# A transformer pair of layers on one core: the orders of blocks and the PSUM banks laid out anew

## The chip, the cores and the metric

The kernel runs on one core of a Trainium2 chip. The metric is the device time of one execution in microseconds (us), lower is better. It is read in several runs; the median before the change is 1641.05 us. The engines are TensorE (PE, matmuls; PEld is its weight load), VectorE (DVE), ScalarE (ACT), GpSimd (POOL) and SyncE (SP, which issues the DMAs). Each takes its own instructions in order, and they meet at semaphores.

## The reference, cut to what matters

The input x is 64 sequences of 128 tokens by 256 channels, ctx is as large. Four layers follow, each with a layer norm in front and a residual behind:

```python
x = x + L0_xattn(layernorm(x), ctx, ctx)   # 16 heads of 16: q, k turned (xpos), q k^T * decay, @ v,
                                           # norm per head, * silu(x g_w^T + g_b), @ out_w^T + out_b
x = x + L0_ffn(layernorm(x))               # xr, xk = mix of token and token before;
                                           # sigmoid(xr W_r^T) * (relu(xk W_k^T)^2 W_v^T)
x = x + L1_xattn(layernorm(x), ctx, ctx)   # q, k, v with bias, softmax(q k^T / 4 + mask), @ v, @ Wo^T + bo
x = x + L1_ffn(layernorm(x))               # silu(x wg^T) * (x wu^T), hidden 768, @ wd^T, weights int * 1/127
```

## The kernel before

The 64 sequences go in 32 groups of two. A group passes through the stages a (first attention), b (first feed-forward), c (second attention) and d (second feed-forward). Each matrix product is made from a high and a low part of its operands: a block `X` multiplies the high part of the activations by the high and the low weights (eight matmuls of 128x256), and a block `X_lo` adds the low part times the high weights (four matmuls). Between them ACT rounds a result out of PSUM to its high part (`x_hi`, `y_hi`, `*_hi`), and DVE or POOL take the difference for the low part (`low`, `a_k_low`, `d_h_lo`, `b_k2_lo` and so on).

The loop is pipelined in software. Pass k works on four groups at once: n = k + 1 (its first products), u = k (stages a and the first half of b), j = k - 1 (second half of b, and c) and i = k - 2 (d). Passes run from k = -1 to 33; the loop proper has 29 passes, the rest stand ahead of it and behind it. The function `body` of each engine writes out by hand the order in which that engine takes its blocks in one pass: SP from line 356, PE from 848, ACT from 1166, DVE from 1501, POOL from 1765. This order is all that sets when work is done, beside the waits.

PSUM has eight banks. `BANK_ITEMS` (line 54) says which results live in which bank and in which order, each with its lag, the passes by which it trails group u. A matmul block waits until the result before its own in the same bank has been read (`r.free`, "drained"), and readers wait until it is written (`r.full`, "filled"). So a row of this table is also a rule on order.

The places that the prediction speaks of:
- `x3_T` (806), `c_x_T` (677), `a_y_T` (596), `a_o_T` (585): transposes by PE of rows that another engine has just written: POOL's normalised rows for d and c (`norm`, 1674, operations at 1685), DVE's gated rows (`a_yg`, 1385), and ACT's copy of the attention result (`osb`, 1048).
- `a_scores(u, s)` (551): 24 matmuls of 32 rows in three rounds of eight for the four banks a_score(4s) to a_score(4s + 3), the low rounds for s = 0 behind `a_k_low` (1347). `a_decay(u, s, g)` (1362) multiplies one bank by the decay mask; `a_attend(u, s)` (568) needs all four. The second set of `a_decay` waits for `a_attend(u, 0)`, whose operand it overwrites.
- `c_rough` (695), `c_max` (1435), `c_parts` (1441), `c_max_T` (720): a rough first score, its row maxima on DVE, and their transpose.
- `a_ssq` (1374), `a_gn` (1712), `a_y` (1378), `a_yg` (1385): the norm per head; `a_gn` is 15 small dependent operations on POOL.
- `b_mixed` (1416), `b_x2` (1423), `c_stats` (1488): DVE's end of stage b and the statistics for c's norm.
- `d_hidden(i, m)`, `d_th`, `d_h`, `d_h_hi`, `d_h_lo`, `d_down(i, m)`: the six parts of the last feed-forward. `h_hi` and `h_lo` have two halves, so part m waits until `d_down_lo` of part m - 2 is done.
- `d_x4` (1474), `store` (344), `c_xb` (1695): the end of d, the store of the result out of CD.xb, and the next residual, which overwrites CD.xb once the store has landed.

Of the kernel before, what the change touches and what calls it, by code (L numbers as in the profile page):

```python
# [139 lines left out]
def build(nc, io):  # L140
    ctx = ExitStack()
    with ctx:
# [178 lines left out]
        def _(sp):  # L321
# [74 lines left out]
        def _(pe):  # L396
# [451 lines left out]
            def body(k):  # L848
# [22 lines left out]
                if i is not None:  # L871
                    d_hidden_lo(i, 0)
# [70 lines left out]
                if u is not None:
                    c_v(u)
                    c_v_lo(u)
                if j is not None:
                    c_attend(j, 1)
                if n is not None:
                    ctx_T(n)
                    a_q(n)  # L950
                if j is not None:
                    c_o_T(j, 1)
# [940 lines left out]
```

## Time and profile before

| | |
|---|---|
| runs | 1633.97, 1641.05, 1642.22 us |
| the profiled execution | 1641.62 us, span 1639.4 us |
| PE busy | 1511.2 us (92%) |
| PEld busy | 1400.0 us (85%) |
| DVE busy | 1298.6 us (79%) |
| ACT busy | 940.7 us (57%) |
| POOL busy | 952.7 us (58%) |
| DMA | 20 GB/s over the span |

The profile is one execution. Times are counted from the start of its span. An engine's busy time counts its instructions; matmuls overlap in it, so how long a block of matmuls holds PE is read from the start of one block to the start of the next. A wait stands in brackets in the timeline, as the idle time and what ended it. L407 and L423 are the lines of the eight-matmul blocks, L414 and L430 of the four-matmul ones, L440 of the transposes, L454, L461 and L466 of the three rounds of scores, L581 of a_attend, L708 of c_rough's first matmuls.

### The profile page before, as it was taken

What the parts mean: (1) busy time and instruction counts of PE and PEld (TensorE: products, weight loads), DVE (VectorE), ACT (ScalarE), POOL (GpSimd) and SP (SyncE); (2) the same over time, 40 slices, a digit from 0 to 9 for tenths busy, and PEclk for the clock granted to TensorE, in tenths of its full rate; (3) what the DMA queues carried; (4) which work ended last, traced back from release to release, by engine and by line L of the source; (5) the groups of instructions that cost most, each with busy time, mean ns of one, the idle gap of its engine ahead of it and who ended that gap; (6) DMA issues with size and microseconds to landing.
All of it is one profiled execution on the core that took longest, in us unless ns stands there. A gap on an engine that the chain in (4) does not pass through costs nothing.

```text
span 1639.4 us, 51842 instructions
## 1 busy us (share of the span) xinstructions
PE 1511.2 (92%) x18178; PEld 1400.0 (85%) x18178; DVE 1298.6 (79%) x2764; ACT 940.7 (57%) x1817; POOL 952.7 (58%) x1651
## 2 busy tenths in 40 slices
PE   0478999999999999999999999999999999999986
PEld 0367998999999899999999999999899999989975
DVE  5367888888888888888888888888888888888863
ACT  3134665655566665556666555565655556666553
POOL 3345665656565566656655665665566666556542
PEclk9888999999999999999999999999999999999999
DMA  6000000000000000000000000000000000000000
GB/s 203 13 14 8 21 19 19 6 19 19 13 19 19 19 6 19 19 13 19 19 19 9 17 19 13 19 19 19 13 13 19 13 19 19 19 14 11 7 8 14
DMA packets 33197, 33.50 MB, mean 20 GB/s; under 512 B 2384, under 2 KB 32784, under 8 KB 33040
## 3 DMA queue, kind: packets, MB, share of 16 engines
q1 hardware_dynamic: 33168, 33.11, 6.5%
q8 instruction: 19, 0.31, 0.1%
q14 instruction: 10, 0.08, 0.0%
HBM read 24.71 MB, written 8.39 MB: 20 GB/s over the span
## 4 chain that ended last, share of the span: by engine, by line
PE 59%; POOL 17%; issue 9%; DVE 7%; ACT 5%; DMA 1%; POOLq 1%; SPq 0%; DVEq 0%; ACTq 0%
PE bank L407 12%; PE bank L423 8%; PE bank L440 7%; PE bank L414 5%; PE bank L430 4%; PE bank L581 4%; PE bank L775 4%; PE bank L836 3%; POOL cd_t L1685 3%; PE bank L454 3%; DVE ab_p L1381 2%; POOL gn_var L1728 2%; PE bank L844 2%; POOL ab_p L1705 2%; PE bank L475 2%
## 5 line engine op out<-in xcount | busy, mean ns | idle before, releaser
L1130 ACT ACTIVATE cd_p<-bank,kcols 128x512 f32<-128x512 f32 x256 | 188.8, 778 | 26.2 <-PE bank L757 26.2
L1367 DVE TENSOR_TENSOR ab_p<-bank,decay 128x512 f32<-128x512 f32 x256 | 159.0, 684 | 50.2 <-PE bank L581 35.6
L1710 POOL TENSOR_TENSOR cd_qk<-cd_qk,q_hi 128x512 f32<-128x512 f32 x32 | 41.6, 1299 | 218.9 <-ACT cd_qk L1102 218.9
L1438 DVE TENSOR_REDUCE mx<-bank 128x4 f32<-128x512 f32 x256 | 158.7, 683 | 12.3 <-PE bank L715 12.3
L1739 POOL TENSOR_TENSOR h_lo<-cd_t,h_hi 128x256 fp32r<-128x256 f32 x192 | 139.4, 740 | 31.7 <-ACT h_hi L1145 30.6
L1749 POOL TENSOR_TENSOR cd_k_lo<-ab_qk,cd_k_hi 128x512 fp32r<-128x512 f32 x32 | 41.6, 1300 | 150.3 <-ACT cd_k_hi L1079 150.3
L1470 DVE SCALAR_TENSOR_TENSOR cd_t<-cd_t,bank 128x256 f32<-128x256 f32 x192 | 79.9, 416 | 42.0 <-ACT cd_t L1138 36.0
L836 PE MATMUL bank<-d_down_hi,h_hi 128*128 128x256 f32 x384 | 106.6, 299 | 2.6 <-DVE mx L1438 1.5
L407 PE MATMUL bank<-cd_x_hi,d_gate_hi 128*128 128x256 f32 x384 | 106.2, 299 | 1.6 <-ACT cd_x_hi L1005 1.6
L407 PE MATMUL bank<-cd_x_hi,d_up_lo 128*128 128x256 f32 x384 | 100.7, 283 | 0.0
L407 PE MATMUL bank<-cd_x_hi,d_up_hi 128*128 128x256 f32 x384 | 100.5, 283 | 0.0
L836 PE MATMUL bank<-d_down_lo,h_hi 128*128 128x256 f32 x384 | 100.3, 282 | 0.0
L407 PE MATMUL bank<-cd_x_hi,d_gate_lo 128*128 128x256 f32 x384 | 100.0, 281 | 0.0
L1705 POOL TENSOR_TENSOR ab_p<-cd_p 128x512 f32<-128x512 f32 x64 | 83.8, 1309 | 15.0 <-DVE cd_p L1333 15.0
L1138 ACT ACTIVATE cd_t<-bank 128x256 f32<-128x256 f32 x192 | 72.2, 376 | 26.6 <-PE bank L414 26.4
L1472 DVE TENSOR_TENSOR cd_t<-bank,cd_t 128x256 f32<-128x256 f32 x192 | 81.5, 425 | 6.6
L414 PE MATMUL bank<-cd_x_lo,d_gate_hi 128*128 128x256 f32 x384 | 85.3, 303 | 0.0
L844 PE MATMUL bank<-d_down_hi,h_lo 128*128 128x256 f32 x384 | 84.6, 302 | 0.4
L1114 ACT ACTIVATE q_hi<-bank,bq 128x256 fp32r<-128x256 f32 x64 | 26.9, 471 | 98.6 <-PE bank L414 98.6
L1145 ACT ACTIVATE h_hi<-cd_t 128x256 fp32r<-128x256 f32 x192 | 76.5, 416 | 8.4 <-DVE cd_t L1472 8.4
L836 PEld LDWEIGHTS bank<-d_down_hi,h_hi 128*128 128x128 f32 x384 | 72.2, 188 | 9.8 <-issue 7.6
L407 PEld LDWEIGHTS bank<-cd_x_hi,d_gate_hi 128*128 128x128 f32 x384 | 72.6, 189 | 6.2 <-issue 2.1
(287 smaller groups left out, 5694.9 us busy)
## 6 DMA issues: line engine op xcount, KB each, us to landing
cin<-in_ctx SPq DMA_DIRECT2D x32, 256.0 KB, 2.7
xin<-in_x SPq DMA_DIRECT2D x32, 256.0 KB, 2.7
out_x<-cd_xb SPq DMA_DIRECT2D x32, 256.0 KB, 2.2
decay<-in_decay SPq DMA_DIRECT2D x1, 1024.0 KB, 7.0
bias<-in_bias SPq DMA_DIRECT2D x1, 512.0 KB, 4.0
ab_p<-in_sel SPq DMA_DIRECT2D x1, 512.0 KB, 4.9
cd_p<-in_d_gate SPq DMA_DIRECT2D x2, 256.0 KB, 2.9
cd_t<-in_d_up SPq DMA_DIRECT2D x2, 256.0 KB, 5.0
```

Of the source, the lines that this page charges most:

```text
L407: pe.matmul(bank[:, o * 256:(o + 1) * 256], w[:, c, col:col + P], x_hi[:, c, :], start=(o == 0 and c == 0 and w is W[n][0]), stop=False, s ...
L414: ins = pe.matmul(bank[:, o * 256:(o + 1) * 256], W[n][0][:, c, col:col + P], x_lo[:, c, :], start=False, stop=(c == NC - 1), skip_group_c ...
L423: pe.matmul(bank[:, s * D:(s + 1) * D], x_hi[:, c, s * P:(s + 1) * P], w[:, c, :], start=(s == 0 and c == 0 and w is W[n][0]), stop=False, ...
L440: ins = pe.transpose(bank[:, o:o + P], src[:, s * D + c * P:s * D + (c + 1) * P], ident[:])
L836: pe.matmul(acc[:, s * D:(s + 1) * D], h_hi[:, i % 2, s * P:(s + 1) * P], w, start=(i == 0 and s == 0 and w is w_hi), stop=False, skip_gro ...
L844: ins = pe.matmul(acc[:, s * D:(s + 1) * D], h_lo[:, i % 2, s * P:(s + 1) * P], w_hi, start=False, stop=(i == NHC - 1), skip_group_check=True)
L1130: act.activation(flat(CD.p[:, g]), bank[:], ACT.Exp, bias=kcols[:, s, 1:2], scale=kcols[:, s, 0:1]).then_inc(r.drained(f"c_score{4 * s + g ...
L1367: dve.tensor_tensor(AB.p[:, g].rearrange("k c a q -> k c (a q)"), bank[:].rearrange("k (c n) -> k c n", c=NC), decay[:].rearrange("k (c h) ...
L1438: dve.tensor_reduce(mx[:].rearrange("q (c g) s a -> q g s c a", g=4)[:, g, s], bank[:].rearrange("q (c a k) -> q c a k", c=NC, a=2), AX_X, ...
L1472: dve.tensor_tensor(CD.t1[:, half_], bank[:, 256:512], CD.t1[:, half_], ALU.mult).then_inc(r.drained(f"hidden{i}"), 1)
L1705: pool.tensor_tensor(rotated[i], products[2 * i], products[2 * i + 1], ALU.add).then_inc(S["a_qk"].sem, 1)
L1739: pool.tensor_tensor(h_lo[:, i % 2, :], CD.t1[:, half_], raw(h_hi[:, i % 2, :]), ALU.subtract).then_inc(S["d_h_lo"].sem, 1)
```

## The change

All instructions stay the same, but for one wait that is added. What changes is the order of the blocks in the bodies of all five engines, at which pass some of them stand, and the banks and their order. PE's blocks in one pass, before (from its start at b_mix) and after:

```
before: b_mix(j) _lo  a_k_T(u)  a_gate(u) _lo  x3_T(i)  a_v(u)  a_scores(u,0)  a_v_lo  d_hidden(i,0)  c_x_T(j)
  d_hidden_lo(0)  a_scores(u,1)  a_attend(u,0)  c_q(j) _lo  d_hidden(1) _lo  a_attend(u,1)  c_rough(j,0)  c_k(u)
  a_o_T(u)  d_down(0)  c_k_lo  c_rough(j,1)  d_hidden(2)  d_down_lo(0)  d_hidden_lo(2)  d_hidden(4)  d_hidden(3)
  d_down(1) _lo  c_max_T(j)  d_hidden_lo(3)  c_scores(j,0)+less_max  d_hidden_lo(4)  d_down(2)  a_y_T(u)
  d_hidden(5)  d_down_lo(2)  a_out(u) _lo  d_hidden_lo(5)  c_attend(j,0)  c_scores(j,1)+less_max  d_down(3)
  x_T(n)  d_down_lo(3)  d_down(4)  c_o_T(j,0)  d_down_lo(4)  d_down(5)  x1_T(u)  d_down_lo(5)  c_v(u) _lo
  c_attend(j,1)  ctx_T(n)  a_q(n)  c_o_T(j,1)  a_q_lo  b_key(u)  c_y_T(j)  b_key_lo  a_k(n) _lo  c_out(j) _lo
  a_q_T(n)  b_recept(u) _lo
after:  a_k_lo(u)  c_out(i)  a_v_lo(u)  c_out_lo  a_q_T(u)  b_recept(j) _lo  b_mix(j) _lo  a_k_T(u)  a_gate(u) _lo
  x3_T(i)  a_scores(u,0)  d_hidden(i,0)  c_x_T(j)  a_scores(u,1)  a_attend(u,0)  c_q(j) _lo  d_hidden_lo(0)
  d_hidden(1) _lo  a_attend(u,1)  c_rough(j,0)  a_o_T(u)  d_hidden(2)  c_rough(j,1)  d_hidden_lo(2)  c_k(u)
  d_down(0)  c_k_lo  d_hidden(3)  d_down_lo(0)  d_hidden(4)  d_down(1)  c_max_T(j)  d_hidden_lo(3)
  c_scores(j,0)+less_max  d_down_lo(1)  d_hidden_lo(4)  a_y_T(u)  d_down(2)  d_hidden(5) _lo  a_out(u) _lo
  d_down_lo(2)  c_attend(j,0)  c_scores(j,1)+less_max  c_o_T(j,0)  x_T(n)  d_down(3)  ctx_T(n)  c_v(u)  x1_T(u)
  d_down_lo(3)  c_attend(j,1)  c_v_lo  d_down(4)  a_q(n)  c_o_T(j,1)  d_down_lo(4)  d_down(5)  a_q_lo
  d_down_lo(5)  a_k(n)  c_y_T(j)  b_key(u) _lo  a_v(n)
```

The orders of the others after the change, one pass each:

```
DVE:  a_rotate(u,0)  low c_y(i)  c_values(j)  b_k2(j)  a_rotate(u,1)  residual(i)  d_stats(i)  a_qv_low(u)
  b_mixed(j)  b_x2(j)  c_stats(j)  a_k_low(u)  c_masks(j)  a_gate(u)  a_decay(u,0: 0,2,3,1)  low x3(i)  low c_x(j)
  a_decay(u,1: 0,1,2,3)  d_h(0)  d_h(1)  c_max(j,0: 3,2,0,1)  a_ssq(u)  c_max(j,1: 1,3,2,0)  c_parts(j)  d_h(2)
  a_sg  a_y  a_yg(u)  d_h(3)  first_stats(n)  low a_y(u)  d_h(4)  residual(u)  b_stats(u)  c_y(j,0)  d_h(5)
  low x(n)  b_shift(u)  c_y(j,1)  [wait c_v(n-1) filled]  low ctx(n)  d_x4(i)
ACT:  c_k_hi(j)  b_k2_hi(j)  values(u)  a_qv_high(u)  b_th(j)  c_kv(j)  a_k_hi(u)  x3_hi(i)  c_x_hi(j)  d_th(0)
  c_q_hi(j)  d_th(1)  osb a_o(u)  plus_bias c_q(j)  d_h_hi(0)  a_o(u)  a_sq(u)  d_h_hi(1)  d_th(2)  qv_high(j)
  qv_low(j)  c_k_biased(u)  a_th(u)  c_mT(j)  d_h_hi(2)  d_th(3)  c_exp(0: 0,1)  a_y_hi(u)  d_h_hi(3)  d_th(4)
  c_exp(0: 2,3)  d_th(5)  d_h_hi(4)  osb c_o0(j)  c_exp(1: 1,0,2,3)  x_hi(n)  b_xs(u)  osb c_o1(j)  d_h_hi(5)
  ctx_hi(n)  b_xk_hi(u)  b_xr_hi(u)  c_y_hi(j)  b_relu(u)
POOL: b_xr_lo(j)  a_rotated(u,0)  c_xb(i)  b_k2_lo(j)  a_rotated(u,1)  c_kcols(j)  norm d(i)  norm c(j)  a_xb(u)
  k_low c(j)  d_h_lo(0)  c_q_lo(j)  a_gn(u)  d_h_lo(1)  d_h_lo(2)  d_h_lo(3)  norm a(n)  d_h_lo(4)  norm b(u)
  d_h_lo(5)  b_xk_lo(u)
SP:   load_x(n)  mask(u)  load_ctx(n)  store(i)
```

The core of the diff: the banks, and the start of PE's, the end of DVE's and the start of POOL's body.

```diff
@@ -52,18 +52,16 @@
 
 
 BANK_ITEMS = {
-    "bank0": [["a_score0", 0], ["a_score4", 0], ["rough3", 1], ["rough6", 1], ["c_score1", 1], ["a_out", 0], ["x_T", -1],
-        ["c_y_T", 1], ["q_T", -1]],
-    "bank1": [["a_score2", 0], ["a_o", 0], ["hidden2", 2], ["c_score0", 1], ["hidden5", 2], ["c_o_T0", 1], ["c_o1", 1],
-        ["recept", 0]],
-    "bank2": [["gate", 0], ["c_x_T", 1], ["hidden1", 2], ["a_o_T", 0], ["rough4", 1], ["hidden4", 2], ["c_score4", 1],
-        ["c_v", 0], ["c_out", 1]],
-    "bank3": [["a_score3", 0], ["c_q", 1], ["rough5", 1], ["hidden3", 2], ["c_o0", 1], ["ctx_T", -1]],
-    "bank4": [["a_score1", 0], ["a_score7", 0], ["rough0", 1], ["rough7", 1], ["max_T", 1], ["a_y_T", 0], ["c_score7", 1]],
-    "bank5": [["k_T", 0], ["hidden0", 2], ["c_k", 0], ["c_score2", 1], ["c_score5", 1], ["c_o_T1", 1], ["k", -1]],
-    "bank6": [["v", 0], ["a_score6", 0], ["rough2", 1], ["d_acc", 2], ["key", 0]],
-    "bank7": [["mix", 1], ["x3_T", 2], ["a_score5", 0], ["rough1", 1], ["c_score3", 1], ["c_score6", 1], ["x1_T", 0],
-        ["q", -1]],
+    "bank0": [["x3_T", 2], ["c_q", 1], ["rough4", 1], ["c_score3", 1], ["c_score6", 1], ["c_o1", 1], ["c_y_T", 1]],
+    "bank1": [["q_T", 0], ["a_score2", 0], ["a_score4", 0], ["hidden1", 2], ["hidden2", 2], ["c_score2", 1], ["c_o0", 1],
+        ["c_o_T0", 1], ["c_v", 0]],
+    "bank2": [["mix", 1], ["a_score0", 0], ["a_score5", 0], ["rough2", 1], ["rough6", 1], ["max_T", 1], ["a_y_T", 0],
+        ["c_score5", 1], ["ctx_T", -1], ["v", -1]],
+    "bank3": [["c_x_T", 1], ["rough7", 1], ["c_score0", 1], ["hidden5", 2], ["x1_T", 0], ["k", -1]],
+    "bank4": [["a_score3", 0], ["a_score7", 0], ["rough3", 1], ["rough5", 1], ["hidden3", 2], ["c_score4", 1], ["q", -1]],
+    "bank5": [["k_T", 0], ["hidden0", 2], ["rough0", 1], ["c_k", 0], ["c_score1", 1], ["a_out", 0], ["x_T", -1], ["key", 0]],
+    "bank6": [["recept", 1], ["a_score1", 0], ["a_o", 0], ["a_o_T", 0], ["d_acc", 2]],
+    "bank7": [["c_out", 2], ["gate", 0], ["a_score6", 0], ["rough1", 1], ["hidden4", 2], ["c_score7", 1], ["c_o_T1", 1]],
 }
 
 def later(it):
...
@@ -851,7 +849,19 @@
                 u = group(k)
                 j = group(k - 1)
                 i = group(k - 2)
-                if j is not None:
+                if u is not None:
+                    a_k_lo(u)
+                if i is not None:
+                    c_out(i)
+                if u is not None:
+                    a_v_lo(u)
+                if i is not None:
+                    c_out_lo(i)
+                if u is not None:
+                    a_q_T(u)
+                if j is not None:
+                    b_recept(j)
+                    b_recept_lo(j)
                     b_mix(j)
                     b_mix_lo(j)
                 if u is not None:
@@ -861,15 +871,11 @@
                 if i is not None:
                     x3_T(i)
                 if u is not None:
-                    a_v(u)
                     a_scores(u, 0)
-                    a_v_lo(u)
                 if i is not None:
                     d_hidden(i, 0)
                 if j is not None:
                     c_x_T(j)
-                if i is not None:
-                    d_hidden_lo(i, 0)
...
-                if i is not None:
-                    d_x4(i)
                 if u is not None:
                     b_shift(u)
-                    c_values(u)
                 if j is not None:
                     c_y(j, 1)
                 if n is not None:
-                    a_rotate(n, 0)
+                    if lives(n - 1):
+                        dve.wait_ge(*r.full(n - 1, "c_v"))
                     low(n, "ctx_T", "a_c_hi", flat(c_lo), flat(c_hi))
-                if j is not None:
-                    low(j, "c_y_T", "c_y_hi", flat(CD.y[:, 1]), flat(CD.y[:, 0]))
-                if u is not None:
-                    dve.wait_ge(*S["b_xr"].after(u))
-                    b_k2(u)
+                if i is not None:
+                    d_x4(i)
...
                 i = group(k - 2)
                 if j is not None:
+                    b_xr_lo(j)
+                if u is not None:
+                    a_rotated(u, 0)
+                if i is not None:
+                    c_xb(i)
+                if j is not None:
+                    b_k2_lo(j)
+                if u is not None:
+                    a_rotated(u, 1)
+                if j is not None:
                     c_kcols(j)
-                    b_k2_lo(j)
-                if u is not None:
-                    a_rotated(u, 1)
                 if i is not None:
                     norm(D_norm, i, "d", CD.xb, CD.t1[:])
```

## Rows read from the trace of the kernel before

**Rows 1.** The page: busy time, share of the span and count; granted TensorE clock, tenths
```profile
PE 1511.2 (92%) x18178; PEld 1400.0 (85%) x18178; DVE 1298.6 (79%) x2764; ACT 940.7 (57%) x1817; POOL 952.7 (58%) x1651
...
PEclk9888999999999999999999999999999999999999
```

**Rows 2.** Waits of PE, 240 to 1440 us: total us, times, longest us
```profile
PE bank L440 <- POOL cd_t L1685: 16.2, 26, 0.6
PE bank L440 <- DVE ab_t L1388: 8.6, 24, 0.4
```

**Rows 3.** Windows, one stretch of steady state: length, busy us and count by engine
```profile
240.00:1440.00 1200.00, 1175.04 (x14283) 1093.37 (x14281) 1005.80 (x2147) 729.45 (x1412) 737.92 (x1288) 1.00 0.05 16
```

**Rows 4.** Timeline of PE, one period: start us, us, line, operands, count, [idle before]
```profile
842.36 0.63 PE L440 MATMUL bank<-ident,ab_t 128*128 128x128 f32 x4 [0.36 <-DVE ab_t L1388]
...
864.16 0.64 PE L430 MATMUL bank<-b_v_hi,ab_y 128*128 128x256 f32 x4
...
864.64 0.60 PE L440 MATMUL bank<-ident,ab_p 128*128 128x128 f32 x4
...
865.00 0.36 PE L423 MATMUL bank<-a_gate_hi,ab_x_hi 128*128 128x256 f32 x1
...
866.03 0.64 PE L430 MATMUL bank<-a_gate_hi,ab_x_lo 128*128 128x256 f32 x4
...
867.30 0.63 PE L440 MATMUL bank<-ident,cd_t 128*128 128x128 f32 x4 [0.64 <-POOL cd_t L1685]
...
869.15 0.41 PE L461 MATMUL bank<-ab_qv_hi,ab_k_lo 32*128 32x256 f32 x8
...
869.39 0.40 PE L466 MATMUL bank<-ab_qv_lo,ab_k_hi 32*128 32x256 f32 x8
...
869.72 0.74 PE L430 MATMUL bank<-a_v_hi,c_lo 128*128 128x256 f32 x4
...
870.30 0.28 PE L407 MATMUL bank<-cd_x_hi,d_gate_hi 128*128 128x256 f32 x1
...
871.26 0.60 PE L440 MATMUL bank<-ident,cd_qk 128*128 128x128 f32 x4
...
872.26 0.51 PE L454 MATMUL bank<-ab_qv_hi,ab_k_hi 32*128 32x256 f32 x8
...
873.17 1.08 PE L581 MATMUL bank<-ab_p,ab_v 128*32 128x128 f32 x32
...
877.22 1.08 PE L581 MATMUL bank<-ab_p,ab_v 128*32 128x128 f32 x32
...
878.24 0.39 PE L708 MATMUL bank<-mask_add,sel 32*128 32x512 bf16 x4
...
878.80 0.39 PE L407 MATMUL bank<-c_hi,c_k_hi 128*128 128x256 f32 x1
...
889.96 0.63 PE L440 MATMUL bank<-ident,ab_t 128*128 128x128 f32 x4 [0.36 <-DVE ab_t L1388]
```

**Rows 5.** Timeline of DVE, the same period
```profile
867.39 0.69 DVE L1350 TENSOR_TENSOR ab_k_lo<-bank,ab_k_hi 128x512 fp32r<-128x512 f32 x1
...
869.82 2.48 DVE L1367 TENSOR_TENSOR ab_p<-bank,decay 128x512 f32<-128x512 f32 x4 [0.45 <-PE bank L466]
...
878.97 2.49 DVE L1438 TENSOR_REDUCE mx<-bank 128x4 f32<-128x512 f32 x4 [0.34 <-PE bank L715]
...
881.79 0.69 DVE L1376 TENSOR_REDUCE ssq<-ab_p 128x32 f32<-128x512 f32 x1 [0.34 <-ACT ab_p L1060]
```

**Rows 6.** Timeline of ACT, the same period
```profile
878.37 0.60 ACT L1050 ACTIVATE ab_qk<-bank 128x512 f32<-128x512 f32 x1
```

**Rows 7.** Timeline of POOL, the same period
```profile
865.52 1.64 POOL L1685 TENSOR_SCALAR cd_t<-cd_xb,d_negmean,d_rstd 128x256 f32<-128x256 f32 x2 [0.22 <-POOL d_rstd L1681]
...
869.14 1.11 POOL L1685 TENSOR_SCALAR cd_qk<-x,cd_negmean,cd_rstd 128x256 f32<-128x256 f32 x2 [0.22 <-POOL cd_rstd L1681]
...
904.52 1.31 POOL L1698 TENSOR_TENSOR cd_xb<-x,bias 128x512 f32<-128x512 f32 x1
```

**Rows 8.** The page, DMA issues: operands, queue, count, KB, median us to landing
```profile
out_x<-cd_xb SPq DMA_DIRECT2D x32, 256.0 KB, 2.2
```

More of the change, by code:

```diff
@@ L879, in body @@
                 if i is not None:
+                    d_hidden_lo(i, 0)
                     d_hidden(i, 1)
@@ L886, in body @@
                 if u is not None:
+                    a_o_T(u)
+                if i is not None:
+                    d_hidden(i, 2)
+                if j is not None:
+                    c_rough(j, 1)
+                if i is not None:
+                    d_hidden_lo(i, 2)
+                if u is not None:
                     c_k(u)
-                    a_o_T(u)
                 if i is not None:
@@ L910, in body @@
                 if i is not None:
+                    d_down_lo(i, 1)
                     d_hidden_lo(i, 4)
-                    d_down(i, 2)
                 if u is not None:
@@ L915, in body @@
                 if i is not None:
+                    d_down(i, 2)
                     d_hidden(i, 5)
-                    d_down_lo(i, 2)
+                    d_hidden_lo(i, 5)
                 if u is not None:
@@ L921, in body @@
                 if i is not None:
-                    d_hidden_lo(i, 5)
+                    d_down_lo(i, 2)
                 if j is not None:
@@ L926, in body @@
                     c_less_max(j, 1)
+                    c_o_T(j, 0)
+                if n is not None:
+                    x_T(n)
                 if i is not None:
@@ L929, in body @@
                 if n is not None:
-                    x_T(n)
+                    ctx_T(n)
+                if u is not None:
+                    c_v(u)
+                    x1_T(u)
                 if i is not None:
                     d_down_lo(i, 3)
+                if j is not None:
+                    c_attend(j, 1)
+                if u is not None:
+                    c_v_lo(u)
+                if i is not None:
                     d_down(i, 4)
+                if n is not None:
+                    a_q(n)
                 if j is not None:
-                    c_o_T(j, 0)
+                    c_o_T(j, 1)
                 if i is not None:
@@ L938, in body @@
                     d_down(i, 5)
-                if u is not None:
-                    x1_T(u)
+                if n is not None:
+                    a_q_lo(n)
                 if i is not None:
                     d_down_lo(i, 5)
-                if u is not None:
-                    c_v(u)
-                    c_v_lo(u)
-                if j is not None:
-                    c_attend(j, 1)
-                if n is not None:
[L949 to L952, printed above, removed]
-                if n is not None:
-                    a_q_lo(n)
-                if u is not None:
-                    b_key(u)
+                if n is not None:
+                    a_k(n)
                 if j is not None:
@@ L959, in body @@
                 if u is not None:
+                    b_key(u)
                     b_key_lo(u)
                 if n is not None:
-                    a_k(n)
-                    a_k_lo(n)
-                if j is not None:
-                    c_out(j)
-                    c_out_lo(j)
-                if n is not None:
-                    a_q_T(n)
-                if u is not None:
-                    b_recept(u)
-                    b_recept_lo(u)
+                    a_v(n)
             pe.wait_ge(load, 16 * NLOAD)
@@ L1225, in body @@
                 if i is not None:
-                    d_h_hi(i, 3)
+                    d_th(i, 5)
                     d_h_hi(i, 4)
@@ L1229, in body @@
                     osb(j, "c_o0", CD.o_sb[0])
-                if i is not None:
-                    d_th(i, 5)
+                    c_exp(j, 1, 1)
+                    c_exp(j, 1, 0)
+                    c_exp(j, 1, 2)
+                    c_exp(j, 1, 3)
+                if n is not None:
+                    x_hi(n, "x_T", AB.x_hi, "a_x_hi")
+                if u is not None:
+                    b_xs(u)
                 if j is not None:
-                    c_exp(j, 1, 2)
-                    c_exp(j, 1, 0)
+                    osb(j, "c_o1", CD.o_sb[1])
                 if i is not None:
@@ L1507, in body @@
                 if u is not None:
+                    a_rotate(u, 0)
+                if i is not None:
+                    low(i, "c_y_T", "c_y_hi", flat(CD.y[:, 1]), flat(CD.y[:, 0]))
+                if j is not None:
+                    c_values(j)
+                    b_k2(j)
+                if u is not None:
                     a_rotate(u, 1)
@@ L1775, in body @@
                     a_rotated(u, 1)
+                if j is not None:
+                    c_kcols(j)
                 if i is not None:
@@ L1800, in body @@
                     b_xk_lo(u)
-                if j is not None:
-                    c_xb(j)
-                if n is not None:
-                    a_rotated(n, 0)
-                if u is not None:
-                    b_xr_lo(u)
             for i in range(0, NW, 2):
```

99 lines of the change are left out of this document (44 added, 55 removed).

## The prediction

> **What bounds the kernel now.** I read the page's busy shares first. TensorE (PE) is busy 92% of the span, VectorE (DVE) 79%, and the granted clock is at its upper level, 2.4 GHz, from the fifth of the 40 slices on [rows 1]. The windows then give one long stretch of steady state: of 1200 us PE is busy 1175.04, DVE 1005.80, ScalarE (ACT) and GpSimd (POOL) about 730 each [rows 3]. So PE sets the pace, and only its idle time and its own work can move the result. PE's waits in that stretch have two lines: 16.2 us in 26 waits at the transposes x3_T, for POOL's normalised rows, and 8.6 us in 24 waits at a_y_T, for DVE [rows 2]. Last I read PE's timeline. a_y_T starts at 842.36 and again at 889.96, so one pass of the loop takes 47.60 us [rows 4]. What a wait costs is more than its idle mark: the four matmuls of gate_lo start at 866.03 and such a block takes 0.48 (864.16 to 864.64), so x3_T could start at 866.51 and starts at 867.30. That is 0.79 lost for 0.64 marked. By the same excess a_y_T loses 0.51. PE's content is thus 47.60 - 0.79 - 0.51 = 46.30 us.
>
> **How I price the new order.** The new file has the same instructions. I cut one pass into four windows at the points where PE may have to wait, and ask of each how long its matmuls take and how long the other engines need; the longer one counts. A released matmul starts 0.14 us after its releaser's end (cd_t ends at 865.52 + 1.64 = 867.16, x3_T starts at 867.30) [rows 4, 7].
>
> **Window 1, mix_lo to a_attend(0).** Old: 864.16 to 873.17, 9.01 us [rows 4]. The change takes a_v, a_v_lo and d_hidden_lo(0) out, so PE reaches the scores sooner, while DVE's queue between them is the old one: b_mixed, b_x2, c_stats, then a_k_low.
> - PE needs, counted from mix_lo: 1.87 to gate_lo, 0.48 for it, 0.36 for x3_T (as 864.64 to 865.00) and 0.34 for the high quarter of scores(0) (0.91 of 872.26 to 873.17 less 0.57 of 869.15 to 869.72). It wants the low part at 3.05. a_k_low ends at 867.39 + 0.69 = 868.08, with the hand-over 868.22, which is mix_lo + 4.06 [rows 4, 5]. A new wait of 1.01. Any rest of the wait at x3_T vanishes in it: x3_T's own operand is late next, but by less.
> - Then 0.57 for the low part, 0.96 for d_hidden(0) (870.30 to 871.26) and 0.10 for the change of form (869.72 to 870.30 is 0.58 for a block of 0.48): PE wants c_x_T at 5.69. Its rows are normalised at 869.14 + 1.11 = 870.25, with the hand-over 6.23 after mix_lo. A wait of 0.54 [rows 4, 7].
> - After c_x_T (0.36) PE wants scores(1) at 6.59. The new banks put a_score4, 5 and 7 behind a_score2, 0 and 3, so three products with the decay must be read first, where two were. They start 0.43 after the last quarter of scores(0) (869.39, 869.82), so at 4.06 + 0.24 + 0.43 = 4.73; the third ends 1.20 + 0.69 later (2.48 for four), 6.76 with the hand-over [rows 4, 5]. A wait of 0.17.
> - a_attend(0) follows 0.91 later, at 7.67. The window changes by -1.34. Without the three waits PE's content would be 5.95, a change of -3.06; if the c normalisation takes 1.64 as d's does [rows 7] instead of 1.11, it is -0.81. I take -1.34, since the operations beside it on DVE are the ones that were beside it.
>
> **Window 2, a_attend(0) to a_attend(1).** d_hidden_lo(0) comes in, 0.48. The second four products wait for a_attend(0) as before and have their 4.05 us and more [rows 4]. +0.48.
>
> **Window 3, a_attend(1) to a_y_T.** Old: 877.22 to 889.96, 12.74 [rows 4]. d_down(2) leaves it. The chain of the gate's other side stays: rough(0) starts 1.02 after a_attend(1); the maxima start 0.73 later (878.97) and, four of them ahead of it in DVE's queue, a_ssq can start 2.45 on, so 3.18 after rough(0). From a_ssq at 881.79 to a_y_T at 889.96 it takes 8.17: POOL's Newton steps and two products [rows 4, 5]. That is 12.37. PE's content is 12.74 - 0.51 - 0.48 = 11.75. The change also takes c_k from between rough(0) and a_o_T. a_attend(1) takes 1.08, ACT starts 0.07 later and copies for 0.60 (877.22 + 1.08 to 878.37), so a_o_T can start 1.89 after a_attend(1), while PE is there at 1.02 + 0.56 = 1.58: a new wait of 0.31, inside the 12.37 [rows 4, 6]. The window changes by -0.37, of which the bounds are -0.99 (content alone) and 0. In POOL's queue d_h_lo(1) now stands behind the Newton steps, and d_th(3) and d_down_lo(1) wait for it; by the same rows it is ready when PE reaches d_down_lo(1), now behind scores. That slack is nearly zero, and I count nothing.
>
> **Window 4, a_y_T round to mix_lo.** Old: 21.80 (842.36 to 864.16) [rows 4]. In come a_v (0.96), a_v_lo and d_down(2) (0.48 each), 1.92. One change fewer from transposes to matmuls: a hi block behind transposes takes 1.03 (865.00 to 866.03) where the plain one takes 0.96, so -0.08 [rows 4]. +1.84, bounds 1.7 and 2.2. No wait in it: a_q_T, k_T, x_T, x1_T and c_y_T each have more matmuls ahead than before. c_out, recept, b_k2, c_values and a_rotate(0) only change sides of the loop's edge. DVE's new wait, for c_v, holds up the low part of ctx_T and behind it d_x4 and the next a_rotate; c_v_lo lies ahead of c_o_T(1), which the c_y before it waits for anyway, so it costs 0, and at most the 0.69 of one DVE operation if that order slipped. SP's queue has xin's load ahead of the mask and cin, all used much later in the pass, and they cost 0; without that cover a load late by an issue would cost under 0.5.
> The trace prices such changes of form one by one: 0.07 from transposes to plain matmuls, 0.10 from 32-row scores to plain ones [rows 4]. By that rule the 0.08 would not be saved, window 4 would be +1.92 and the result 2 us later; the rows show the 0.07, so I keep it.
>
> **The sum.** -1.34 + 0.48 - 0.37 + 1.84 = +0.61 us per pass. 29 passes run in the loop and two beside it are nearly full; I take 30: +18.3 us. Prologue and end keep their chains, 0 within 5 us. The profiled execution took 1641.62 (span 1639.4), the median of the runs is 1641.05: the forecast is 1660.
>
> **The rivals.**
> - *Faster: PE is never held.* If results come as early as PE wants them, both old waits go and only the content is left, 46.30: 1.30 less per pass, 39 us, 1603. For it: the old waits are real, and DVE, ACT and POOL are idle a fifth to two fifths of the time [rows 2, 3]. Against it: the three chains of window 1 are queues of dependent operations whose ends the rows show; it holds only if b_mixed to a_k_low and to c_x_T take 1 to 1.7 us less than now. From 0.6 us less per pass the sign turns.
> - *Balance.* The new waits are half of what I sum, as 0.6 us of the 1.7 in window 1 would do. Then 1641, within 8 us.
> - *Slower through the output store.* POOL's c_xb moves behind the next a_rotated(0) and ahead of b_k2_lo, a_rotated(1) and the d normalisation; it waits for the store that follows d_x4, now DVE's last operation of a pass. The store lands 2.2 us after issue [rows 8], which ends about where POOL arrives. Were it 2 us later, c_xb (1.31 [rows 7]) and all behind it would shift; about 0.9 us are spare ahead of d's normalisation, and the rest passes x3_T and outlasts the 1.01 wait by some 0.5: 15 us more, 1675.
>
> **Chances.** The forecast 0.50, with its own range 1648 to 1672 (0.4 us a pass either way, from the bounds of windows 1 and 4); balance 0.18; faster 0.17; the store 0.15. Within 0.5%, 8 us, is what a measurement can't tell from no change. Slower by more: nearly all of the forecast and the store, 0.63; same 0.20; faster 0.17. The range 1620 to 1685 leaves out most of the fast rival and the tail of the slow one.
>
> **What would show it.** Right: x3_T's wait shrinks or goes and PE waits at the low part of scores(0) for a_k_low (near 1 us, each pass), at c_x_T for POOL (0.5), at a_o_T for ACT (0.3) and still at a_y_T (0.3 to 0.5); pass 48.2; the content between waits about 45.8 to 46.3. Wrong: none of these on PE's list and a pass under 47.3; or c_xb waiting for the store by more than 1 us each pass.

## The result, and the profile after

The changed kernel takes 1681.81 us (median of 4 runs, 1678.84 to 1681.99), the kernel before beside it 1641.45. The ratio is 1.0252, with a 95% interval of 1.0225 to 1.028. It is slower, as forecast, but by 40 us where 18 to 19 were forecast, and above the 1648 to 1672 us that the forecast was given as its own range. The profiled execution has a span of 1679.9 us, 40.5 more than before.

The page after, busy times and granted clock, answers to [rows 1]:

```profile
PE 1528.4 (91%) x18178; PEld 1403.0 (84%) x18178; DVE 1328.1 (79%) x2764; ACT 953.2 (57%) x1817; POOL 976.3 (58%) x1651
...
PEclk9788999999999999999999999999999999999998
```

The 18178 matmuls are the same, and PE's busy time is 17 us more; how that is shared out between the matmuls themselves and the refilling behind a wait, this row doesn't tell. The granted clock stays at its upper level from the fifth slice to the last but one; only the last slice has 0.8 where it had 0.9. PE's waits from 240 to 1440 us (total, times, longest), and the window of that stretch, answer to [rows 2] and [rows 3]:

```profile
PE bank L438 <- DVE ab_t L1386: 19.1, 24, 0.8
PE bank L438 <- POOL cd_qk L1685: 8.8, 25, 0.4
PE bank L459 <- DVE ab_k_lo L1348: 7.8, 25, 0.3
PE bank L590 <- ACT ab_qk L1053: 6.1, 25, 0.2
```

```profile
240.00:1440.00 1200.00, 1155.12 (x13944) 1063.66 (x13943) 1005.11 (x2089) 717.97 (x1372) 735.83 (x1250) 1.00 0.05 16
```

The wait at x3_T is gone from this list, a_y_T's has more than doubled, and three new lines stand there, each once a pass: POOL's rows for c_x_T, a_k_low at the low part of scores(0), and ACT's copy for a_o_T. In 1200 us PE is busy for 1155.12 instead of 1175.04, and runs 13944 matmuls instead of 14283.

The timeline of PE after, one pass, from mix_lo over x3_T, the rounds of scores(0), c_x_T, scores(1), a_attend(0), a_attend(1), c_rough(0), a_o_T and a_y_T to the next mix_lo; it answers to [rows 4]:

```profile
834.91 0.65 PE L428 MATMUL bank<-b_v_hi,ab_y 128*128 128x256 f32 x4
...
837.54 0.63 PE L438 MATMUL bank<-ident,cd_t 128*128 128x128 f32 x4
...
838.10 0.51 PE L452 MATMUL bank<-ab_qv_hi,ab_k_hi 32*128 32x256 f32 x8
...
838.92 0.51 PE L459 MATMUL bank<-ab_qv_hi,ab_k_lo 32*128 32x256 f32 x8 [0.31 <-DVE ab_k_lo L1348]
...
841.17 0.63 PE L438 MATMUL bank<-ident,cd_qk 128*128 128x128 f32 x4 [0.35 <-POOL cd_qk L1685]
...
841.73 0.51 PE L452 MATMUL bank<-ab_qv_hi,ab_k_hi 32*128 32x256 f32 x8
...
842.64 1.08 PE L579 MATMUL bank<-ab_p,ab_v 128*32 128x128 f32 x32
...
847.18 1.08 PE L579 MATMUL bank<-ab_p,ab_v 128*32 128x128 f32 x32
...
848.19 0.40 PE L706 MATMUL bank<-mask_add,sel 32*128 32x512 bf16 x4
...
849.07 0.63 PE L590 MATMUL bank<-ident,ab_qk 128*128 128x128 f32 x4 [0.25 <-ACT ab_qk L1053]
...
860.03 0.63 PE L438 MATMUL bank<-ident,ab_t 128*128 128x128 f32 x4 [0.80 <-DVE ab_t L1386]
...
883.75 0.65 PE L428 MATMUL bank<-b_v_hi,ab_y 128*128 128x256 f32 x4
```

One pass takes 883.75 - 834.91 = 48.84 us instead of 47.60. Cut into the windows of the prediction:

| window | before | forecast | after |
|---|---|---|---|
| 1, mix_lo to a_attend(0) | 9.01 | 7.67 | 7.73 |
| 2, a_attend(0) to a_attend(1) | 4.05 | 4.53 | 4.54 |
| 3, a_attend(1) to a_y_T | 12.74 | 12.37 | 12.85 |
| 4, a_y_T to mix_lo | 21.80 | 23.64 | 23.72 |
| a pass | 47.60 | 48.21 | 48.84 |

Three windows came out within 0.08 us. Window 3 is 0.48 longer than forecast, three quarters of what a pass misses. DVE after, from a_ssq over a_y (`gn_rstd`) to a_yg, answers to [rows 5]:

```profile
851.35 0.67 DVE L1374 TENSOR_REDUCE ssq<-ab_p 128x32 f32<-128x512 f32 x1
...
857.53 1.20 DVE L1379 TENSOR_TENSOR ab_p<-ab_t,gn_rstd 128x512 f32<-128x512 f32 x1 [0.81 <-POOL gn_rstd L1732]
...
858.77 1.11 DVE L1386 TENSOR_TENSOR ab_t<-ab_p 128x512 f32<-128x512 f32 x1
```

POOL after: a_rotated(0), c_xb, the slow Newton step, and the two d_h_lo, answer to [rows 7]:

```profile
828.19 1.30 POOL L1705 TENSOR_TENSOR ab_p<-cd_p 128x512 f32<-128x512 f32 x1 [1.31 <-DVE cd_p L1331]
...
829.44 1.31 POOL L1698 TENSOR_TENSOR cd_xb<-x,bias 128x512 f32<-128x512 f32 x1
...
856.07 0.76 POOL L1728 TENSOR_TENSOR gn_var<-gn_sq,gn_neg_half 128x32 f32<-128x32 f32 x1
...
857.46 1.88 POOL L1739 TENSOR_TENSOR h_lo<-cd_t,h_hi 128x256 fp32r<-128x256 f32 x2
```

From a_ssq at 851.35 to a_y_T at 860.03 it is 8.68 us, where the forecast took over 8.17 from the trace before. The last step of it, a_yg, takes 1.11 us. POOL runs d_h_lo(1) and d_h_lo(2) in that time. d_h_lo(2) stood there already; d_h_lo(1) is what the new order has put behind a_gn. They take 1.88 for two where one takes about 0.73. The same two lines of DVE over 25 passes before, and 24 after (count, busy us, mean ns, idle before):

```profile
L1381 DVE TENSOR_TENSOR ab_p<-ab_t,gn_rstd 128x512 f32<-128x512 f32 x25 | 31.2, 1248 | 20.2 <-POOL gn_rstd L1732 20.2
L1388 DVE TENSOR_TENSOR ab_t<-ab_p 128x512 f32<-128x512 f32 x25 | 17.7, 709 | 0.9
```

```profile
L1379 DVE TENSOR_TENSOR ab_p<-ab_t,gn_rstd 128x512 f32<-128x512 f32 x24 | 28.9, 1206 | 19.5 <-POOL gn_rstd L1732 19.5
L1386 DVE TENSOR_TENSOR ab_t<-ab_p 128x512 f32<-128x512 f32 x24 | 26.6, 1108 | 0.8
```

a_yg has gone from 709 to 1108 ns. a_y was long already, 1248 ns, beside the one d_h_lo(2) of the old order: the forecast had carried an operation that was being held up as if it were its own length.

### The profile page after: what moved, and what is told of

The parts are those of the page before. It is cut to its first block, busy times and chain, and to the rows that moved or that the text cites. A ratio compares the mean times of both kernels' runs of the same rounds, so it can differ in the third digit from the quotient of the medians.

```text
span 1679.9 us, 51987 instructions
## 1 busy us (share of the span) xinstructions
PE 1528.4 (91%) x18178; PEld 1403.0 (84%) x18178; DVE 1328.1 (79%) x2764; ACT 953.2 (57%) x1817; POOL 976.3 (58%) x1651
## 4 chain that ended last, share of the span: by engine, by line
PE 62%; DVE 14%; POOL 13%; issue 7%; DMA 1%; ACT 1%; POOLq 1%; SPq 0%; DVEq 0%; ACTq 0%
PE bank L421 14%; PE bank L405 8%; PE bank L428 8%; PE bank L438 7%; PE bank L412 5%; PE bank L579 4%; PE bank L773 4%; PE bank L834 4%; DVE mx L1436 3%; POOL gn_var L1728 2%; DVE ab_p L1379 2%; DVE ab_t L1386 2%; PE bank L473 2%; PE bank L842 2%; PE bank L452 2%
## 5 line engine op out<-in xcount | busy, mean ns | idle before, releaser
L1739 POOL TENSOR_TENSOR h_lo<-cd_t,h_hi 128x256 fp32r<-128x256 f32 x192 | 160.5, 843 | 405.2 <-ACT h_hi L1148 405.2
L1133 ACT ACTIVATE cd_p<-bank,kcols 128x512 f32<-128x512 f32 x256 | 181.8, 780 | 19.2 <-PE bank L755 19.2
L412 PE MATMUL bank<-cd_x_lo,d_up_hi 128*128 128x256 f32 x384 | 77.5, 283 | 0.0
L1008 ACT ACTIVATE ab_y<-bank 128x512 fp32r<-128x512 f32 x32 | 19.2, 601 | 99.7 <-PE bank L438 99.7
L579 PE MATMUL bank<-ab_p,ab_v 128*32 128x128 f32 x2048 | 71.3, 281 | 3.3 <-DVE ab_p L1365 3.3
L405 PEld LDWEIGHTS bank<-cd_x_hi,d_up_hi 128*128 128x128 f32 x384 | 73.3, 191 | 0.0
```

Of the source, the lines that this page charges most:

```text
L405: pe.matmul(bank[:, o * 256:(o + 1) * 256], w[:, c, col:col + P], x_hi[:, c, :], start=(o == 0 and c == 0 and w is W[n][0]), stop=False, s ...
L412: ins = pe.matmul(bank[:, o * 256:(o + 1) * 256], W[n][0][:, c, col:col + P], x_lo[:, c, :], start=False, stop=(c == NC - 1), skip_group_c ...
L579: ins = pe.matmul(o[32 * g:32 * g + 32, (c * GS + s) * P:(c * GS + s + 1) * P], v, AB.p[:, g, c, par, :], start=(par == 0), stop=(par == 1 ...
L1133: act.activation(flat(CD.p[:, g]), bank[:], ACT.Exp, bias=kcols[:, s, 1:2], scale=kcols[:, s, 0:1]).then_inc(r.drained(f"c_score{4 * s + g ...
L1739: pool.tensor_tensor(h_lo[:, i % 2, :], CD.t1[:, half_], raw(h_hi[:, i % 2, :]), ALU.subtract).then_inc(S["d_h_lo"].sem, 1)
```

## The experiments

Theory A: a pass is the sum of windows; in each the longer counts, PE's matmuls or the chain through the other engines. What is missing in window 3 is DVE held up by POOL: a DVE operation with both operands in SBUF and a POOL operation that reads SBUF go one after the other. Theory B: PE's own stream has become slower in the new order, and the waits only stand beside that, or a bound lies in the engines' queues as a whole. Theory C: a_y and a_yg are long for a reason of their own, not because of POOL.

### One part undone: a_v back around the scores

```diff
 PE:   x3_T(i)
+      a_v(u)
       a_scores(u, 0)
+      a_v_lo(u)
 PE:   a_k_lo(u)  c_out(i)
-      a_v_lo(u)
       c_out_lo(i) ... b_key_lo(u)
-      a_v(n)
 ACT:  - values(u) behind b_k2_hi     + values(u) behind x_hi(x3_T)
 BANK_ITEMS:  bank2 - ["v", -1]       bank3 + ["v", 0] ahead of c_x_T
```

> The changed kernel with one part undone: a_v(u) and a_v_lo(u) stand again on either side of scores(u,0), its ACT reader values(u) behind x3's rounding, its bank is bank3. Theory A (a pass is the sum of its windows, and between mix_lo and a_attend(0) the chains behind b_mixed set the length, so matmuls put there cost little): the window from mix_lo to a_attend(0) grows from 7.73 to about 8.1 us, the window round the loop's edge loses 1.43, a pass goes from 48.85 to about 47.8 us, the median to about 1649 us, and PE's wait for a_k_low at scores(0) and the one for POOL at c_x_T go. Theory B (PE's own stream became slower in the new order, by more changes between forms of matmuls and their bank order; the waits only stand beside it): the stream is nearly the same here, so the median stays at 1676 to 1682 us.

Measured: 1673.68 us, 1.0232 (1.0215 to 1.0249) of the kernel before; a pass takes 48.72 us. That is 8 us under the changed kernel, but the kernel before, measured beside it, took 1636.69 instead of 1641.45. By the pass (48.84 to 48.72) and by the ratios (1.0252 to 1.0232, with intervals that overlap) it gained 3 to 4 us, where Theory A wanted 33. PE's waits in it:

```profile
PE bank L438 <- POOL cd_t L1683: 28.3, 25, 1.1
PE bank L438 <- DVE ab_t L1384: 19.5, 25, 0.8
PE bank L590 <- ACT ab_qk L1050: 6.2, 25, 0.2
```

The two waits of window 1 did go, as expected. But a new one of 1.1 us stands at x3_T. The matmuls I had taken from the loop's edge had covered a chain I had not followed there: key_lo, b_relu, b_k2, a_rotate(1), the residual, d's statistics and norm. In this run the residual starts at 825.48, right behind a_rotate, though c_out_lo's last matmul ended at 824.77; in the changed kernel it still waited 0.5 us for c_out. PE comes to x3_T 1.43 us earlier, the length of the two blocks, and loses 1.30 there again (829.76, where gate_lo ends, to 831.06). So the expectation failed on one window, and the run alone doesn't tell A from B. If it is that chain, matmuls ahead of x3_T must be free:

```diff
+      a_v(u)
       x3_T(i)
-      a_v(u)
       a_scores(u, 0)
```

> The changed kernel with a_v and a_v_lo back around scores(u,0) (1674 us alone), and x3_T(i) behind a_v(u). In the run with v back alone PE lost some 1.3 us a pass at x3_T, since the chain from key_lo over b_k2, rotate, residual and d's norm had lost the matmuls that covered it. Theory A: a_v covers 0.95 of it, 0.85 us a pass net, about 1648 us. Theory B (PE's own stream is slower in the new order): no gain, 1670 us or more.

Measured: 1645.81 us, 1.0065 (1.0048 to 1.0082), a pass of 47.77. One block moved by one place gives 28 us, where 26 were expected. B, as the cause of more than a small rest, is out: the banks and nearly all of the new orders are still there. PE's waits in it:

```profile
PE bank L438 <- DVE ab_t L1385: 19.6, 25, 0.8
PE bank L590 <- ACT ab_qk L1051: 6.1, 25, 0.2
PE bank L438 <- POOL cd_t L1684: 4.5, 25, 0.2
```

x3_T's 1.1 has become 0.2, and nothing took its place.

### A chain of window 1 made longer

```diff
 DVE:  b_x2(j)
+      a_k_low(u)
       c_stats(j)
-      a_k_low(u)
       c_masks(j)
```

> The changed kernel with a_k_low(u) ahead of c_stats(j) in DVE's queue, nothing else. Theory A (between mix_lo and a_attend(0) the queue behind b_mixed sets the length, at last the rows for c_x_T): PE's wait for a_k_low at scores(0) goes, c's statistics come 0.6 us later, so PE waits about 1.1 us at c_x_T instead of 0.5, and a pass grows by 0.6 us: about 1699 us. Theory B (PE's stream is the bound): within 5 us of the changed kernel, 1677 to 1687 us.

Measured: 1696.42 us, 1.0372 (1.035 to 1.0393); a pass takes 49.29. Its first waits of PE:

```profile
PE bank L438 <- POOL cd_qk L1686: 33.2, 24, 1.4
PE bank L438 <- DVE ab_t L1386: 19.0, 24, 0.8
PE bank L590 <- ACT ab_qk L1053: 5.8, 24, 0.2
```

The wait for a_k_low is gone, and that for c_x_T grew from 0.35 to 1.4 marked, more than the 1.1 expected, and the whole got slower by 15 us, 0.45 a pass (20 us by the ratios to the kernel before, measured beside each). Nothing was moved on PE, so its content is the same, and the time can only have come through DVE's queue. In the changed kernel the queue behind b_mixed sets window 1, and its last item counts, the rows for c_x_T, not its first.

### POOL beside a_y and a_yg

In the changed kernel first, two steps, the second on top of the first:

```diff
 POOL: c_q_lo(j)
+      d_h_lo(i, 1)
       a_gn(u)
-      d_h_lo(i, 1)
+      wait until a_yg(u) is done      (second step only)
       d_h_lo(i, 2)
```

> The changed kernel with POOL's d_h_lo(1) again ahead of a_gn. Theory A (DVE's a_y and a_yg have both operands in SBUF and are held up by a POOL operation that runs beside them; in the changed kernel two d_h_lo run there, so a_y takes 1.20 and a_yg 1.11 us): only d_h_lo(2) is left beside a_y, a_yg takes 0.69 us, while a_gn starts about 0.5 us later; a_y_T moves by less than 0.15 us a pass, the median stays at 1678 to 1686 us. Theory C (a_yg's 1.11 us has another cause than POOL's work): a_yg stays at 1.1 us and the later a_gn costs 0.4 to 0.5 us a pass, 1694 to 1697 us.

> As the run before it (d_h_lo(1) ahead of a_gn), and POOL waits for a_yg ahead of d_h_lo(2), so that no POOL work lies beside a_y and a_yg. Theory A: a_y and a_yg take 0.69 us each, a_y_T comes about 0.45 us earlier in its window than in the changed kernel, 1668 us. Theory C: a_y stays near 1.2 us, and the median is 1690 us or more.

Measured: 1680.32 us (1.0274, 1.0256 to 1.0291) and 1664.90 us (1.0172, 1.0152 to 1.0192). DVE's two lines in the first and in the second:

```profile
L1379 DVE TENSOR_TENSOR ab_p<-ab_t,gn_rstd 128x512 f32<-128x512 f32 x24 | 28.8, 1199 | 27.0 <-POOL gn_rstd L1732 27.0
L1386 DVE TENSOR_TENSOR ab_t<-ab_p 128x512 f32<-128x512 f32 x24 | 16.6, 692 | 0.8
```

```profile
L1386 DVE TENSOR_TENSOR ab_t<-ab_p 128x512 f32<-128x512 f32 x25 | 17.3, 693 | 0.8
L1379 DVE TENSOR_TENSOR ab_p<-ab_t,gn_rstd 128x512 f32<-128x512 f32 x25 | 17.3, 692 | 32.6 <-POOL gn_rstd L1732 32.6
```

With one d_h_lo left, a_yg is back at 692 ns and a_y stays at 1199; with none, both take 692 ns. Theory C falls: the product with the broadcast operand takes as long as the plain one. The first step trades a later a_gn for a free a_yg and ends where it was: a_gn starts 1.47 us behind a_ssq instead of 0.88, since d_h_lo(1) is now ahead of it, and from a_ssq to a_y_T it is 8.66 us, beside 8.68 in the changed kernel. So the move of d_h_lo(1) costs its half microsecond in either place, once through POOL's queue and once through a_yg. The second step brings the chain to 8.17 in about half of its passes and to 8.40 in the others, and gives 15 us on the first.

The same wait in the kernel before, that and nothing else:

> The kernel before, with one wait added: POOL waits for a_yg ahead of d_h_lo(2), so that it doesn't read SBUF beside a_y and a_yg. Theory A (an operation of DVE with both operands in SBUF and a POOL operation that reads SBUF run one after the other): a_y falls from 1.25 to 0.69 us, a_y_T is ready 0.5 us earlier and PE's wait there (0.36 marked, 0.51 lost) goes: 0.5 us a pass, 14 to 16 us, 1621 to 1624 us against 1637 of the kernel before. Theory C (the product itself takes that long, with its broadcast operand): a_y stays at 1.25 us and the time stays within 4 us of the kernel before.

Measured: 1627.15 us, 0.9906 (0.9889 to 0.9922): faster. A pass takes 46.97 instead of 47.62, a_y 693 ns instead of 1248, and PE's wait at a_y_T is gone from its list. From a_ssq to a_y_T it is 7.71 us instead of 8.16. An added wait makes the kernel faster, by 15 us as expected.

Then the cost added instead of taken away, once with a read and once without:

```diff
 POOL: d_h_lo(i, 2)
+      pool.tensor_tensor(spare[:], decay[:, 0:4, :], decay[:, 4:8, :], ALU.add)   # one run
+      pool.memset(spare[:], 0.0)                                                # the other
```

> The kernel before, with one POOL operation added behind d_h_lo(2), a sum of two 128x512 constants into a spare tile, in a stretch of 2.5 us in which POOL is idle; its result isn't used. Theory A: it holds up a_yg, which takes 1.5 to 2 us instead of 0.71, a_y_T comes 0.8 to 1.2 us later, and PE waits as much more in every pass: 25 to 37 us more. Theory C: POOL has the time to spare and nothing waits for the result, so the time stays within 4 us of the kernel before.

> As the run with the added sum, but the added POOL operation is a fill with zeros, which writes SBUF and reads nothing. Theory A in the form that it is reading that excludes: a_yg stays at 0.71 us and the time within 4 us of the kernel before. If any work on POOL holds DVE up: a_yg grows and the time with it, by the length of the fill.

Measured: 1656.60 us (1.0076, 1.0055 to 1.0096) with the sum, 1641.26 us (0.9991, 0.9982 to 1.0001) with the fill, beside 1642.51 of the kernel before. DVE's lines with the sum, then with the fill:

```profile
L1389 DVE TENSOR_TENSOR ab_t<-ab_p 128x512 f32<-128x512 f32 x25 | 39.8, 1592 | 0.9
L1382 DVE TENSOR_TENSOR ab_p<-ab_t,gn_rstd 128x512 f32<-128x512 f32 x25 | 30.0, 1201 | 20.2 <-POOL gn_rstd L1733 20.2
```

```profile
L1382 DVE TENSOR_TENSOR ab_p<-ab_t,gn_rstd 128x512 f32<-128x512 f32 x25 | 31.2, 1248 | 20.2 <-POOL gn_rstd L1733 20.2
L1389 DVE TENSOR_TENSOR ab_t<-ab_p 128x512 f32<-128x512 f32 x25 | 17.7, 709 | 0.9
```

With the sum a_yg takes 1592 ns in the mean; with the fill both lines are those of the kernel before to the nanosecond. So the mechanism holds, but on the median the size in time does not: 14 us where 25 to 37 stood. The profiled execution is the slowest of the four (1667.19; the others took 1650.56 to 1657.17), 25 us over, and in it most passes take 48.57 us, 0.97 more than before, as much as a_yg grew in them (1658 ns for 693). In a few a_yg takes 1107, and some passes near them take 47.9. How many of these the faster executions had, no trace shows.

What the fill controls is a_y, not a_yg. One pass of that run, POOL's d_h_lo(2) and the fill, DVE's a_y and a_yg:

```profile
887.54 0.73 POOL L1740 TENSOR_TENSOR h_lo<-cd_t,h_hi 128x256 fp32r<-128x256 f32 x1
888.21 0.53 POOL L1791 MEMSET spare<- 128x512 f32 x1
...
887.55 1.27 DVE L1382 TENSOR_TENSOR ab_p<-ab_t,gn_rstd 128x512 f32<-128x512 f32 x1 [0.81 <-POOL gn_rstd L1733]
888.85 0.69 DVE L1389 TENSOR_TENSOR ab_t<-ab_p 128x512 f32<-128x512 f32 x1
```

The fill takes 0.53 us where the sum takes 1.74. It lies beside the second half of a_y and ends at 888.74, before a_yg starts at 888.85. a_y ends 0.55 us after d_h_lo(2) with the fill beside it and without it, so the fill didn't hold it up; the sum, which starts at the same place, lasts until a_y is over and 1.14 us more, and holds up a_yg. Whether a fill beside a_yg would do nothing either, no run shows.

### x3_T behind a_v in the kernel before, and both gains

> The kernel before, with one block moved on PE alone: x3_T(i) stands behind a_v(u) instead of ahead of it. Theory A (a pass is the sum of windows; matmuls put ahead of a late operand cost nothing up to the length of the wait): the 0.79 us lost at x3_T go, the other waits are set by their own chains and stay, 0.7 to 0.8 us a pass, 1613 to 1617 us. Theory B (waits stand beside a bound set elsewhere, by the queues of DVE and POOL as a whole): the wait only moves to scores(0), c_x_T or a_y_T, and the time stays within 5 us.

Measured: 1627.50 us, 0.9913 (0.9897 to 0.993), a pass of 46.99. What is left of PE's waits:

```profile
PE bank L440 <- DVE ab_t L1389: 8.7, 25, 0.4
```

The wait at x3_T is gone and no wait took its place, but the gain is 15 us, not the 20 to 24 of 0.7 to 0.8 us a pass: of 0.79 us a pass 0.63 came. What is missing stands right behind x3_T: scores(0) starts 0.53 us behind x3_T (860.57 to 861.10), where plain matmuls start 0.36 behind transposes [rows 4]. So the last try puts a_v_lo between the two, together with POOL's wait:

```diff
 PE:   a_gate_lo(u)
-      x3_T(i)
       a_v(u)
+      x3_T(i)
+      a_v_lo(u)
       a_scores(u, 0)
-      a_v_lo(u)
 POOL: a_gn(u)
+      wait until a_yg(u) is done
       d_h_lo(i, 2)
```

> The kernel before with POOL's wait for a_yg ahead of d_h_lo(2), which gave 0.991 of its time alone, and x3_T(i) moved behind a_v(u), now with a_v_lo(u) between it and scores(u,0) (x3_T directly ahead of scores alone gave 0.991 too). Theory A: the two gains lie in different windows and add, and the transposes now stand between plain matmuls, so a block of scores behind them does not start 0.17 us late: 1642 - 15 - 17, about 1609 us, between 1606 and 1613. Theory B (a bound set elsewhere): less than the sum, 1618 us or more.

Measured: 1612.78 us, 0.986 (0.9844 to 0.9877), a pass of 46.50, at the slow end of the 1606 to 1613 expected. PE's list of waits from 240 to 1440 us is empty, and the window reads:

```profile
240.00:1440.00 1200.00, 1198.79 (x14670) 1118.38 (x14669) 1016.47 (x2194) 745.83 (x1448) 750.34 (x1322) 1.00 0.06 17
```

This version beats both kernels. And the changed kernel, with all that was found put in (v back, x3_T behind a_v, d_h_lo(1) ahead of a_gn, the wait for a_yg):

> The same as the run with v back and x3_T behind a_v, with d_h_lo(1) ahead of a_gn and POOL's wait for a_yg ahead of d_h_lo(2). Theory A: the gain of 16 us by these two adds: about 1632 us, at or under the kernel before, with the changed kernel's banks and nearly all of its orders. Theory B: 1655 us or more.

Measured: 1632.64 us, 0.9975 (0.9966 to 0.9985), a pass of 47.25; without x3_T's move it was 1657.26 us, 1.0135 (1.0115 to 1.0155), whose expectation rests on the first run's missed one:

> The changed kernel with both: a_v and a_v_lo back on either side of scores(u,0), and no POOL work beside a_y and a_yg. Theory A: the two gains add, since they lie in different windows: 1682 - 33 - 14, about 1635 us, so the same as or just under the kernel before. Theory B with C: above 1670 us.

The gain of POOL's part in it, 16 us (1673.68 to 1657.26), is about the one seen alone; the miss there is the wait at x3_T again. So four small moves take the changed kernel from 2.5% over the kernel before to 0.25% under it.

## Why the prediction was right and wrong

The direction and the places of the new waits were right. The size was not, and the step that failed is the chain of window 3.

- **What bounds the kernel.** Right: PE sets the pace, and waits filled or freed come back in full or nearly so (0.63 of 0.79 at x3_T; the last version has no wait, and its 46.50 a pass stand beside the 46.30 I had read as PE's content).
- **Window 1.** Right, 7.73 for 7.67. Counted from mix_lo, the low part of scores(0) starts at 4.01 (4.06 forecast), c_x_T at 6.26 (6.23), scores(1) at 6.82 (6.76). How it is shared out was off: the marked wait for a_k_low is 0.31, since x3_T was itself 0.27 late (837.54, where gate_lo from 836.79 leaves 837.27) and scores start 0.56 behind x3_T. That scores(1) waits for three decays wasn't told apart from the same lateness there, 0.56 behind c_x_T: both give 841.73. The run with a_k_low early shows that this chain is the bound. My bound of -0.81 for a slow c normalisation should have been -0.98: the 0.17 for the third decay would have gone inside it.
- **Window 2.** Right, 4.54 for 4.53.
- **Window 3.** Here it failed, by the term of 8.17 us from a_ssq to a_y_T, which is 8.68. The window grew by 0.11 where I had -0.37 and 0 as the upper bound. I had written that the rest of the chain stays, and had counted nothing for the move of d_h_lo(1) behind a_gn, which I had costed only by who waits for it. What it does while it runs is hold up DVE: a_yg by 0.4. POOL is held up too: the Newton step at 856.07, beside DVE's a_sg at 856.03, which reads two operands in SBUF, takes 0.76 where the steps beside it take 0.25; before it was 0.58, so this is near 0.2 more. That makes the 0.5, less 0.07 that a_y got shorter. The runs with and without POOL beside them show the 0.4, and the 0.5 of a_y that stood in both kernels, as POOL's doing; the 0.2 is read from the overlap alone. The wait at a_o_T came as forecast (0.25 marked) and cost nothing of its own, inside the chain.
- **Window 4.** Right, 23.72 for 23.64, for the changed kernel. That no wait lies in it held with less to spare than I had said: "more matmuls ahead than before" named the operands of transposes, not the chain from key_lo over DVE's queue to d's norm, which the first experiment then met.
- **Change of form.** The 0.07 after transposes stands in both traces, so the saving was real, but window 4 still came out at +1.92 and not at +1.84: c_o_T(0), which now stands right behind the 32-row matmuls of c_scores(1), takes 0.49 where it took 0.36. What I had left out of the sum altogether is that scores directly behind transposes start 0.17 later than plain matmuls do (0.53 for 0.36 with x3_T behind a_v; 0.56 for 0.39 where the transposes have waited), twice a pass in the changed kernel. The chains of window 1 hid most of it there, and the run with x3_T moved shows it. The Trainium skill, "TensorEngine Tiling (Array Packing)", Key Properties, says that a change of the tiling mode drains TensorE; the trace agrees, with 0.17 us at that place. That window 4 came out at the +1.92 which I had given for the other reading of that rule is chance, since the rows still show the 0.07.
- **The sum.** The start and the end were to be unchanged within 5 us. From the first group's a_yg to the last's the span grew by 36.7 us; up to the first it is 0.8 shorter, and from the last to the end it is 88.4 instead of 83.9, 4.5 longer. So of the 22 us missed, 18 to 19 are the 0.63 of a pass, and 4 are the end. I can't put these 4 down to the new order: the granted clock of that stretch is 0.90 instead of 0.96, and in the runs with the fill and with the wait alone, which leave PE's order at the end as it was before, the stretch takes 86.6 us at 0.92 and 88.7 at 0.88.
- **The rivals.** The faster one fell, since the chains took what their rows said or more; balance fell too (its 0.6 of the 1.7 us is a third of the waits of window 1, not half). The store fell: POOL's c_xb starts at 829.44 right behind a_rotated(0), which ends at 829.49 by its record, so it waits for no store; DVE's added wait for c_v cost nothing (the low part of ctx_T starts 0.35 behind c_y). The change also drops one of DVE's waits, the one for b_xr ahead of b_k2. That the measured time lies near the 1675 of the store's case is chance: the rows show another reason.

## What to carry to other kernels

Where one engine is saturated, cut its stream at the places where it can wait and compare two lengths per piece, matmuls against chain; that forecast three of four windows to 0.1 us, and blocks moved out of a piece whose chain is longer give back no more than the chain lets go (here 1.28 of 1.92 us) while they cost their full length where they go. When an operation is moved in a queue that nobody waits for, ask also what runs beside it in its new place: here POOL's 0.7 us cost DVE 0.4 to 0.5, as much as it would have held up the next operation in its old place, and a wait that keeps POOL away from DVE's critical pair gave 0.9%. A row that lasts longer than others of its kind (here 1.25 us where 0.69 is usual) can hide a stall, which no list of waits shows; here it was the cheapest thing to win.

## What the runs showed of the hardware

I had not expected an operation of DVE with two operands in SBUF and a reading operation of POOL to exclude each other so fully: a_y takes 0.69 us alone and 1.25 beside a d_h_lo of 0.73, a_yg 0.69 alone and 1.11 or 1.66 beside POOL. Each time the DVE operation ends 0.55 us after the POOL operation that it ran beside (a_y after d_h_lo(2) in the kernel before; a_yg after the second d_h_lo in the changed kernel, and after the added sum). A POOL operation that only writes, beside a_y, did not lengthen it. The Trainium skill, "SBUF — State Buffer", section Who interferes with whom, says that a Vector instruction with two SBUF inputs contends with a GpSimd instruction that reads SBUF, not with one that only writes it; its section Summary: rules for kernel authors adds that the second one to issue blocks fully until the first finishes. The runs agree, with these numbers. The other side shows too: a normalisation of 2 x 0.56 us on POOL takes 1.64 beside b_x2 of DVE [rows 7], and did so again in the changed kernel, with 1.60.
